# The last three value products of a wide place, done at the end of its own step instead of inside the next one

## The chip, the cores and the metric

The kernel runs on one core of one Trainium2 chip. The metric is the device time of one execution in microseconds, the median of three runs. The engines are called as in the profile: PE is TensorE (PEld its weight loads), DVE is VectorE, ACT is ScalarE, POOL is GpSimd, SP is the engine that issues the DMAs.

## The reference, cut to what matters

A block of a transformer: half a feed-forward layer, attention, half a feed-forward layer, each with a residual. The attention keeps, in every row, only the 205 largest rotated scores (all of them in the first rows), and the softmax runs over those that are kept.

```python
qr = apply_rope(q, cos, sin); kr = apply_rope(k, cos, sin)        # 32 heads, 8 key heads, 2048 rows
draft = jnp.einsum('bhqd,bhkd->bhqk', qr, kr) + causal
_, draft_indices = jax.lax.top_k(draft, num_remain)               # num_remain = 2048 - int(2048 * 0.9)
mask = mask.at[b_idx, h_idx, s_idx, draft_indices].set(0.0)
scores = jnp.einsum('bhqd,bhkd->bhqk', qr, kr) / np.sqrt(HD) + mask
out = jnp.einsum('bhqk,bhkd->bhqd', jax.nn.softmax(scores, -1), v)
```

## The kernel before, in words

The program has three phases, one after the other: the first feed-forward half with the projections (phase_a), the attention (phase_b), and the output projection with the second feed-forward half (phase_c). The change is in phase_b, on PE alone.

**Places.** phase_b works through 128 places. A place is one key head (a group of four query heads) and one tile of 128 query rows; the tile with index i needs i + 1 key blocks of 128 columns. Even groups take the tiles upwards (1 to 16 blocks), odd groups downwards (16 to 1), so the widths run 1 to 16, 16 to 1, and so on, four times. NARROW is 8. A place with more than eight blocks is called wide here; there are 64, in four runs of sixteen: 9, 10, ... 16, 16, ... 10, 9 blocks.

**What is done for a place.** PE computes its scores, a head at a time (`scores`, L850 to L856; a head of a wide place has two chunks, one PSUM slot each). DVE copies them out of PSUM (`evacuate`, L1136). ACT counts signs against a threshold three times (`sign`, L983), POOL corrects the threshold in between, DVE shifts the scores (L1148), makes keys (L1161) and finds the nearest eight (L1163), chooses the exact threshold (`choose`), and writes a mask (L1277). Whether the choice held is a verdict: DVE writes `bad`, PE adds it over the rows (`flags`, the product L921), DVE reads it (`read_flag`, L1181), and, if a row failed, searches anew (`fall_back`). After that DVE releases the place with a memset (`go`, L1317). Then PE does the place's T units: per key block two score products transposed, four mask products (`weights`, L869, L871, L875), ACT takes the exponential into pT (L992), and PE multiplies pT with the values into PSUM bank 6 (`values`, L903, float32, two matmul records each). When the last value product of a place is done, ACT copies bank 6 out (`turned`, L1007), which frees it for the next place, and PE turns the copy back (`turn_back`, L913).

**Steps.** The engines run the same steps, with the work of several places in each. The step that does the T units of place p (here "the step of p") also computes on PE the scores of heads 1, 2 and 3 of place p + 3 (here score 1, score 2, score 3) and head 0 of place p + 4 (score 0'). Their positions among the units are fixed by the shares R_AT and NEXT_R_AT: with ten blocks score 2 comes after the second unit, with eleven to fourteen after the third, with fifteen and sixteen after the fourth. Score 1 comes first in the step, except with sixteen blocks, where it follows the first unit. After all units of p comes the verdict's product of place p + 1. All of this is one order on PE, written out by hand, and each engine works strictly in its own order.

**The value products.** They lag three units behind: after the units' number n, the value product n - 3 is done. So the last three value products of a place are done in the next step, one behind each of its first three units, and the first value product of the next place comes behind its fourth unit, when `turned` has freed bank 6.

**Waits that matter here.** The first unit of a place waits for all four masks and for `go`. A unit waits until the exponential of the unit two before it is done (two PSUM banks): the third unit waits for the first's exponential. ACT begins a step with four sign counts of its own (against `tiny`, for the place after p) and takes the first exponential behind them. DVE begins a step with the evacuation of score 0' of the step before and then waits for these four counts (L1152). Score 2's first chunk waits until DVE has evacuated score 1's first chunk, which DVE does after L1152 and the keys and the maximum of one head; score 3 waits in the same way one head later.

```python
weights(p, kb)
seen += 1
values(blocks_before[p] + kb - LAG)
if seen == min(LAG, blocks[p]):
    values(blocks_before[p] - 1)
```

Of the kernel before, what the change touches and what calls it, by code (L numbers as in the profile page):

```python
# [650 lines left out]
N = len(PLACE)  # L651
# [12 lines left out]
NARROW = TILES // 2  # L664
# [4 lines left out]
def phase_b(nc, b, dram):  # L669
# [3 lines left out]
    blocks = [i + 1 for i in tile_of]  # L673
    searched = [i > 0 for i in tile_of]
    chosen = [sum(searched[:p]) for p in range(N + 1)]
    blocks_before = [sum(blocks[:p]) for p in range(N + 1)]
# [3 lines left out]
    def here(p):  # L680
        return 0 <= p < N

    def searching(p):
        return here(p) and searched[p]
# [29 lines left out]
    def spread(events, n):  # L714

        at = [[] for _ in range(n + 1)]
        for f, e in events:
            at[math.ceil(f * n) if e[0] == "F" else int(f * n)].append(e)
        return at

    with ExitStack() as ctx:
# [58 lines left out]
        with nc.Block() as block:  # L780
# [52 lines left out]
            def _(pe):  # L833
                done_pv = [0]

                def scores(p, h):
                    if h == 0:
                        pe.wait_ge(qload[p % QS], 16 * 7 * (p // QS + 1))
                        if p % TILES == 0:
                            pe.wait_ge(kload[group[p] % 2], 16 * 7 * (group[p] // 2 + 1))  # L840
                    for c in range(chunks[p]):
                        n = chunk_no[p, h, c]
                        if n >= 2:
                            pe.wait_ge(sm["evac"], n - 1)
                        w = min(CHUNK, width[p] - c * CHUNK)
                        for j in range(0, w, BANK):
                            wj = min(BANK, w - j)
                            col = c * CHUNK + j
                            diag = col + wj == width[p]
                            nc.tensor.matmul(r_slot(n)[:, j:j + wj], q_sb[:, p % QS, 0, h, :],  # L850
                                             k_sb[:, group[p] % 2, 0, col:col + wj], start=True, stop=False)
                            last = nc.tensor.matmul(r_slot(n)[:, j:j + wj], q_sb[0:K1, p % QS, 1, h, :],  # L852
                                                    k_sb[0:K1, group[p] % 2, 1, col:col + wj], start=False, stop=not diag)
                            if diag:
                                last = nc.tensor.matmul(r_slot(n)[:, j + wj - P:j + wj], b.eye16[:, :],  # L855
                                                        b.future16[:, :], start=False, stop=True)  # L856
                        last.then_inc(sm["rs"], 1)

                def weights(p, kb):

                    n = unit_no["T", p, kb]
                    if kb == 0:
                        pe.wait_ge(sm["mask"], REP * (p + 1))
                        pe.wait_ge(sm["go"], p + 1)
                        pe.wait_ge(sm["ex"], unit_no["M", p, 0] + 1)
                    if n >= 2:
                        pe.wait_ge(sm["ex"], n - 1)
                    bank, cols = 4 + n % 2, slice(kb * P, (kb + 1) * P)
                    nc.tensor.matmul(psum[:, bank, :], k_sb[:, group[p] % 2, 0, cols],  # L869
                                     q_sb[:, p % QS, 0, :, :].rearrange("p h n -> p (h n)"), start=True, stop=False)  # L870
                    nc.tensor.matmul(psum[:, bank, :], k_sb[0:ONES_AT + PARTS_OF_MAX, group[p] % 2, 1, cols],  # L871
                                     q_sb[0:ONES_AT + PARTS_OF_MAX, p % QS, 1, :, :].rearrange("p h n -> p (h n)"),
                                     start=False, stop=False)
                    for h in range(REP):
                        last = nc.tensor.matmul(psum[:, bank, h * P:(h + 1) * P], mk[:, p % 2, h, cols], b.eye16[:, :],  # L875
                                                start=False, stop=(h == REP - 1))
                    last.then_inc(sm["st"], 1)

                def maxima(p):

                    n = unit_no["M", p, 0]
                    pe.wait_ge(sm["mf"], p + 1)
                    if n >= 2:
                        pe.wait_ge(sm["ex"], n - 1)
                    for h in range(REP):
                        last = nc.tensor.matmul(psum[0:ONES_AT + PARTS_OF_MAX, 4 + n % 2, h * P:(h + 1) * P],
                                                mm[:, p % 2, h, :], b.eye16_minus[:, :], start=True, stop=True)
                    last.then_inc(sm["st"], 1)

                def values(upto):  # L890

                    while done_pv[0] <= upto:
                        n = done_pv[0]
                        done_pv[0] += 1
                        p = max(q for q in range(N) if blocks_before[q] <= n)
                        kb = n - blocks_before[p]
                        pe.wait_ge(sm["ex"], unit_no["T", p, kb] + 1)
                        if kb == 0:
                            if p % TILES == 0:
                                pe.wait_ge(vload[group[p] % 2], 16 * (group[p] // 2 + 1))  # L900
                            if p:
                                pe.wait_ge(sm["ot"], p)
                        nc.tensor.matmul(psum[0:VP, 6, :], v_sb[:, group[p] % 2, kb, :], pT[:, n % PTS, :],  # L903
                                         start=(kb == 0), stop=(kb == blocks[p] - 1)).then_inc(sm["pv"], 1)
# [12 lines left out]
                def flags(p):  # L917
                    if p >= 2:
                        pe.wait_ge(sm["norm"], p - 1)
                    pe.wait_ge(sm["bad"], chosen[p + 1])  # L920
                    nc.tensor.matmul(psum[:, 7, FLAGS:FLAGS + REP], b.ones16[:, :], bad[:, p % 2, :],  # L921
                                     start=True, stop=True).then_inc(sm["flagged"], 1)
# [3 lines left out]
                for j in range(-2, N + 2):  # L926
                    todo = units[j]
                    events = []
                    if here(j + 2):
                        events += [(f, ("R", j + 2, h + 1)) for h, f in enumerate(R_AT)]  # L930
                    if searching(j):
                        events.append((FLAG_AT, ("F", j, 0)))
                    if here(j + 3):
                        events.append((NEXT_R_AT, ("R", j + 3, 0)))
                    at = spread(events, len(todo))
                    seen, back = 0, not here(j - 2)
                    held = None
                    for n in range(len(todo) + 1):
                        for kind, p, h in at[n]:
                            if kind == "R":  # L940
                                scores(p, h)
                            elif back:
                                flags(p)
                            else:
                                held = p
                        if n == len(todo):
                            break
                        kind, p, kb = todo[n]
                        if kind == "M":
                            maxima(p)  # L950
                            continue
# [5 lines that stand above are left out]
                        if not back and seen == min(LAG + 2, blocks[p]):  # L957
                            turn_back(j - 2)
                            back = True
                            if held is not None:  # L960
                                flags(held)
                    if j == N:
                        values(blocks_before[N] - 1)
                    if j == N + 1:
                        turn_back(N - 1)

# [402 lines left out]
```

## Time and profile before

| what | value |
|---|---|
| median of three runs | 4169.12 us (4164.02 to 4169.69) |
| the profiled execution's own time | 4167.25 us |
| its span, first to last instruction | 4165.5 us |
| PE busy | 3328.5 us (80%) |
| DVE busy | 3184.1 us (76%) |
| ACT busy | 2684.5 us (64%) |
| POOL busy | 1282.4 us (31%) |
| mean granted clock of TensorE | 0.907 of full speed |

Busy time is an average over three phases with different limits; what one step of phase_b costs is read from the timeline of that step. In timeline rows the first number is the start in microseconds from the beginning of the span, the second the length; behind them stand engine, line, operation, tiles written and read, the shape, the count of instructions merged into the row, and in brackets how long the engine had been idle and what ended it. A granted clock of 1.0 is 2.4 GHz and 0.5 is 1.2 GHz.

### The profile page before, as it was taken

To read this page: it belongs to the slowest core of one execution; us is meant where nothing else is said; L and a number is where in the kernel's file an instruction comes from. 1 tells how busy PE (TensorE), PEld (TensorE's weight loads), DVE (VectorE), ACT (ScalarE), POOL (GpSimd) and SP (SyncE) were. 2 spreads that over 40 slices of the span, in tenths; PEclk is the share of its full clock that TensorE was granted. 3 is DMA by queue.
4 is the path that set the end of the run, shared out by engine and by line. 5 is a ranking of instruction groups with operands and counts; after the bars stand their busy time and mean duration, and the time that the engine had idled before them with its cause. 6 is when DMAs were issued, how large, how long until landed. Compare 5 with 4: busy or idle time off the path is not lost. (4 is left out here: it accounts for less than half of the span.)

```text
span 4165.5 us, 54025 instructions
## 1 busy us (share of the span) xinstructions
PE 3328.5 (80%) x15624; PEld 1554.3 (37%) x15864; DVE 3184.1 (76%) x6410; ACT 2684.5 (64%) x4577; POOL 1282.4 (31%) x3980
## 2 busy tenths in 40 slices
PE   6999947887688777886876688888777888887997
PEld 3444423333233333332333233333333333333444
DVE  4666759888888798887887888888688898883333
ACT  1222228888588688886886788888688888882111
POOL 1222224322133543222344332333443223341000
PEclk9999968999899889998997899999879999998998
DMA  3111220000010110000001000010110000002221
GB/s 115 65 64 64 79 58 17 11 9 9 7 21 15 25 27 12 9 8 15 16 20 35 12 10 10 10 21 12 24 30 13 10 7 10 13 16 95 76 76 46
DMA packets 221736, 123.85 MB, mean 30 GB/s; under 512 B 188164, under 2 KB 206852, under 8 KB 221316
## 3 DMA queue, kind: packets, MB, share of 16 engines
q1 hardware_dynamic: 221316, 119.36, 10.2%
q8 instruction: 128, 2.10, 0.2%
q14 instruction: 292, 2.39, 0.2%
HBM read 76.28 MB, written 42.99 MB: 29 GB/s over the span
## 5 line engine op out<-in xcount | busy, mean ns | idle before, releaser
L903 PE MATMUL banks<-pT,v_sb 128*65 128x512 f32 x2176 | 1177.8, 625 | 26.5 <-ACT oT L1007 25.1
L992 ACT ACTIVATE pT<-banks 128x512 f32<-128x512 f32 x1088 | 635.6, 592 | 503.1 <-PE banks L875 495.8
L850 PE MATMUL banks<-k_sb,q_sb 128*128 128x512 bf16 (+3 forms) x1188 | 470.1, 396 | 336.6 <-DVE sc L1136 298.8
L1136 DVE TENSOR_SCALAR_CACHE_REDUCE sc<-banks 128x1024 f32<-128x1024 f32 (+7 forms) x768 | 673.9, 903 | 41.5 <-PE banks L855 30.0
L1163 DVE MAX8 near<-keys 128x8 f32<-128x256 f32 (+14 forms) x480 | 653.5, 1361 | 16.5
L983 ACT ACTIVATE junk<-sc,t_all 128x256 fp8e4<-128x256 f32 (+14 forms) x480 | 599.4, 1249 | 34.2 <-DVE sc L1136 32.4
L983 ACT ACTIVATE junk<-sc,tt 128x256 fp8e4<-128x256 f32 (+14 forms) x480 | 597.0, 1246 | 4.1 <-POOL tt L1047 4.1
L983 ACT ACTIVATE junk<-sc,tiny 128x256 fp8e4<-128x256 f32 (+14 forms) x480 | 595.3, 1246 | 0.9 <-DVE sc L1148 0.8
L852 PE MATMUL banks<-k_sb,q_sb 96*128 96x512 bf16 (+3 forms) x1280 | 497.1, 399 | 89.6 <-DVE sc L1136 84.4
L869 PE MATMUL banks<-q_sb,k_sb 128*128 128x512 bf16 x940 | 380.8, 405 | 175.3 <-DVE mk L1277 85.4
L875 PEld LDWEIGHTS banks<-eye,mk 128*128 128x128 bf16 x4352 | 356.2, 102 | 294.9 <-issue 61.6
L871 PE MATMUL banks<-q_sb,k_sb 99*128 99x512 bf16 x1088 | 440.1, 404 | 19.3 <-DVE mk L1277 8.8
L875 PE MATMUL banks<-eye,mk 128*128 128x128 bf16 x4352 | 445.0, 227 | 0.0
L850 PEld LDWEIGHTS banks<-k_sb,q_sb 128*128 128x128 bf16 x1280 | 137.2, 107 | 699.9 <-DVE sc L1136 480.5
L1161 DVE TENSOR_SCALAR keys<-sc,flip 128x256 int32<-128x256 int32 (+14 forms) x480 | 394.5, 822 | 4.5 <-DVE flip L1154 0.3
L1148 DVE TENSOR_SCALAR sc<-sc,tt 128x256 f32<-128x256 f32 (+14 forms) x480 | 360.4, 814 | 29.9 <-POOL tt L1068 29.8
L372 PE MATMUL banks<-wqkv,a_xT 128*128 128x512 f32 x768 | 359.1, 615 | 18.8 <-ACT a_xT L171 18.8
L1277 DVE TENSOR_SCALAR mk<-sc,dk 128x256 bf16<-128x256 f32 (+14 forms) x480 | 370.6, 814 | 0.0
L1044 POOL TENSOR_SCALAR dd<-sgn,tab 128x4 f32<-128x4 f32 x120 | 84.2, 702 | 745.3 <-ACT junk L983 745.2
L1057 POOL TENSOR_SCALAR pw_b<-sgn,tab 128x4 f32<-128x4 f32 x120 | 37.6, 313 | 773.2 <-ACT junk L983 766.4
L869 PEld LDWEIGHTS banks<-q_sb,k_sb 128*128 128x128 bf16 x1088 | 113.1, 104 | 409.5 <-issue 162.8
L903 PEld LDWEIGHTS banks<-pT,v_sb 128*65 128x65 f32 x2176 | 227.1, 146 | 41.2 <-issue 32.3
(230 smaller groups left out, 4342.7 us busy)
## 6 DMA issues: line engine op xcount, KB each, us to landing
q_sb<-scratch_qk SPq DMA_DIRECT2D x896, 32.0 KB, 1.9
scratch_qk<-parts SPq DMA_DIRECT2D x16, 960.0 KB, 3.7
a_x<-in_x SPq DMA_DIRECT2D x16, 512.0 KB, 4.3
scratch_x<-a_x SPq DMA_DIRECT2D x16, 512.0 KB, 3.0
scratch_attn<-o_sb SPq DMA_DIRECT2D x128, 64.0 KB, 1.6
c_xn<-scratch_attn SPq DMA_DIRECT2D x16, 512.0 KB, 3.6
c_x<-scratch_x SPq DMA_DIRECT2D x16, 512.0 KB, 4.5
out<-c_x SPq DMA_DIRECT2D x16, 512.0 KB, 2.6
```

The costliest lines, as they stand in the source:

```text
L850: nc.tensor.matmul(r_slot(n)[:, j:j + wj], q_sb[:, p % QS, 0, h, :], k_sb[:, group[p] % 2, 0, col:col + wj], start=True, stop=False)
L852: last = nc.tensor.matmul(r_slot(n)[:, j:j + wj], q_sb[0:K1, p % QS, 1, h, :], k_sb[0:K1, group[p] % 2, 1, col:col + wj], start=False, sto ...
L869: nc.tensor.matmul(psum[:, bank, :], k_sb[:, group[p] % 2, 0, cols], q_sb[:, p % QS, 0, :, :].rearrange("p h n -> p (h n)"), start=True, s ...
L871: nc.tensor.matmul(psum[:, bank, :], k_sb[0:ONES_AT + PARTS_OF_MAX, group[p] % 2, 1, cols], q_sb[0:ONES_AT + PARTS_OF_MAX, p % QS, 1, :, : ...
L875: last = nc.tensor.matmul(psum[:, bank, h * P:(h + 1) * P], mk[:, p % 2, h, cols], b.eye16[:, :], start=False, stop=(h == REP - 1))
L903: nc.tensor.matmul(psum[0:VP, 6, :], v_sb[:, group[p] % 2, kb, :], pT[:, n % PTS, :], start=(kb == 0), stop=(kb == blocks[p] - 1)).then_in ...
L983: nc.scalar.activation(junk[:, n % 2, 0:w], s, ACT.Sign, bias=bias, scale=scale, accum_out=into, saturate=False)\
L992: nc.scalar.activation(pT[:, tn % PTS, :], psum[:, 4 + n % 2, :], ACT.Exp, scale=SCALE)\
L1136: v.tensor_scalar(sc[:, p % SCS, h, c * CHUNK:c * CHUNK + w], r_slot(n)[:, 0:w], 0.0, None, ALU.add, ALU.max, accum_out=mx[:, p % 4, c, h: ...
L1161: link(v.tensor_scalar(z.bitcast(I32), sc[:, p % SCS, h, 0:width[p]].bitcast(I32), 2, flip[:, h:h + 1], ALU.logical_shift_right, ALU.bitwi ...
L1163: v.max(near[:, h, :], z).then_inc(sm["key"], 1)
L1277: v.tensor_scalar(mk[:, p % 2, h, 0:width[p]], sc[:, p % SCS, h, 0:width[p]], low, MASKED, ALU.is_lt, ALU.mult).then_inc(sm["mask"], 1)
```

## The change

At the end of a step, behind the verdict's product, the value products that are still due are done at once when the place whose units the step has done is wide. Before, this was done only at the end of the last place of all. `values` itself is not changed: it does whatever is still due, in order, and waits for each exponential. So for the 64 wide places the last three value products move from behind the first three units of the next step to the end of their own step. Narrow places keep the old order.

```diff
-                    if j == N:
-                        values(blocks_before[N] - 1)
+                    if j == N or here(j - 1) and blocks[j - 1] > NARROW:
+                        values(blocks_before[j] - 1)
                     if j == N + 1:
                         turn_back(N - 1)
```

## Rows read from the trace of the kernel before

**Rows 1.** The page, part 1: busy time, share of span, instructions.

```profile
PE 3328.5 (80%) x15624; PEld 1554.3 (37%) x15864; DVE 3184.1 (76%) x6410; ACT 2684.5 (64%) x4577; POOL 1282.4 (31%) x3980
```

**Rows 2.** The waits: who waited for whom, us in total, times, longest.

```profile
PE banks L850 <- DVE sc L1136: 298.8, 104, 18.8
...
DVE dirn L1152 <- ACT junk L983: 203.0, 97, 4.2
```

**Rows 3.** Timeline, all engines: start of the upward thirteen-block step.

```profile
2503.00 1.08 ACT L992 ACTIVATE pT<-banks 128x512 f32<-128x512 f32 x2
...
2503.74 0.18 PE L921 MATMUL banks<-bad,ones 128*128 128x4 bf16 x1 [0.36 <-DVE o_sb L1286]
...
2507.69 0.06 DVE L1317 MEMSET fb<- 128x1 f32 x1
...
2508.95 0.61 PE L850 MATMUL banks<-k_sb,q_sb 128*128 128x512 bf16 x1 [5.04 <-DVE sc L1136]
...
2512.45 0.63 PE L869 MATMUL banks<-q_sb,k_sb 128*128 128x512 bf16 x1
...
2513.07 0.23 DVE L1152 TENSOR_SCALAR dirn<-sgn,tab 128x4 int32<-128x4 f32 x1 [3.03 <-ACT junk L983]
...
2513.73 1.14 PE L903 MATMUL banks<-pT,v_sb 128*65 128x512 f32 x2
2513.97 0.60 ACT L992 ACTIVATE pT<-banks 128x512 f32<-128x512 f32 x1 [0.93 <-PE banks L875]
...
2515.37 1.02 PE L903 MATMUL banks<-pT,v_sb 128*65 128x512 f32 x2
...
2516.23 0.38 PE L869 MATMUL banks<-q_sb,k_sb 128*128 128x512 bf16 x1
...
2516.71 1.21 DVE L1136 TENSOR_SCALAR_CACHE_REDUCE sc<-banks 128x1024 f32<-128x1024 f32 x1
...
2516.89 1.02 PE L903 MATMUL banks<-pT,v_sb 128*65 128x512 f32 x2
...
2517.98 0.39 PE L850 MATMUL banks<-k_sb,q_sb 128*128 128x512 bf16 x1
```

**Rows 4.** Timeline of PE around score 2 of the upward fourteen-block step.

```profile
2551.92 1.02 PE L903 MATMUL banks<-pT,v_sb 128*65 128x512 f32 x2
...
2555.26 0.61 PE L850 MATMUL banks<-k_sb,q_sb 128*128 128x512 bf16 x1 [2.31 <-DVE sc L1136]
```

**Rows 5.** Windows from score 2 to score 3, thirteen and fourteen blocks: busy, PEclk.

```profile
2517.98:2523.39 5.41, 5.31 (x30) 2.41 (x30) 5.38 (x7) 4.53 (x7) 0.00 (x0) 1.00 0.00 0
2555.26:2563.37 8.11, 8.11 (x38) 3.50 (x39) 8.04 (x10) 4.48 (x9) 0.00 (x0) 0.81 0.00 0
```

**Rows 6.** Timeline of PE: first matmul after three other waits.

```profile
2419.96 0.39 PE L850 MATMUL banks<-k_sb,q_sb 128*128 128x512 bf16 x1 [2.00 <-DVE sc L1136]
...
2831.38 0.58 PE L869 MATMUL banks<-q_sb,k_sb 128*128 128x512 bf16 x1 [2.00 <-DVE mk L1277]
...
3614.24 0.38 PE L869 MATMUL banks<-q_sb,k_sb 128*128 128x512 bf16 x1 [2.90 <-issue]
```

**Rows 7.** Timeline of DVE and PE, downward thirteen-block step: evacuation, then score 2.

```profile
2777.61 1.21 DVE L1136 TENSOR_SCALAR_CACHE_REDUCE sc<-banks 128x1024 f32<-128x1024 f32 x1
...
2779.93 0.38 PE L850 MATMUL banks<-k_sb,q_sb 128*128 128x512 bf16 x1
```

**Rows 8.** Timeline of ACT, downward nine-block step.

```profile
2892.80 0.59 ACT L1007 ACTIVATE oT<-banks 65x512 f32<-65x512 f32 x1 [1.11 <-PE banks L903]
```

**Rows 9.** Timeline of PE, a step that begins behind a new search on DVE.

```profile
1052.34 0.59 PE L869 MATMUL banks<-q_sb,k_sb 128*128 128x512 bf16 x1 [23.09 <-issue]
...
1053.57 1.92 PE L903 MATMUL banks<-pT,v_sb 128*65 128x512 f32 x2
```

**Rows 10.** Windows: the same second sixteen-block step in two runs of places.

```profile
2656.90:2695.80 38.90, 33.78 (x170) 14.89 (x172) 31.95 (x46) 31.28 (x43) 11.01 (x29) 0.91 0.04 9
3438.50:3476.00 37.50, 32.46 (x169) 14.28 (x171) 31.94 (x46) 31.24 (x43) 11.08 (x29) 0.95 0.04 9
```

## The prediction, made before the change was run

> **What bounds the kernel now.** First the page: PE, DVE and ACT are busy 80, 76 and 64% [rows 1], so no engine is full and the waits decide. The list of waits then shows that the engines wait for each other in a ring: DVE waits for ACT's sign counts at the start of nearly every step (203 us) and PE for DVE's evacuations (298.8 us) [rows 2]. The timeline of one wide step shows the ring [rows 3]. The verdict's product is at 2503.74 and the last exponentials end at 2504.08. ACT then makes its sign counts, and DVE, which has waited 3.03 us for them, starts at 2513.07. One head of keys later it evacuates the first chunk of score 1, 2516.71 + 1.21 = 2517.92, and PE starts score 2 at 2517.98, 0.06 us later. From score 2 on PE is packed to the end of the step: 5.31 of 5.41 us in the window up to score 3 [rows 5]. So the step's length is: last exponentials, four counts, the first part of DVE's work, score 2, PE's packed rest. What PE does between the verdict and score 2 has spare time.
>
> That spare time now lies mostly ahead of the first work of the step. PE waits 5.04 us for score 1, because DVE reads the verdict, finishes the masks, releases the place (2507.69) and evacuates first [rows 3]. The matmul behind the wait lasts 0.61 us and that of the first unit 0.63, where score 2's last 0.39: the granted clock is at its lower level, 1.2 GHz, after the wait, and at 2.4 GHz when score 2 comes. The low clock here is paid out of spare time. Three value products fill the rest: they start at 2513.73, 2515.37 and 2516.89, the last ending at about 2517.9, when score 2 becomes free.
>
> **The change part by part.** *The products themselves.* None is added or removed. Units with a value product repeat every 1.52 us at full clock (2515.37 to 2516.89), and the unit itself takes 0.66 of it (2516.23 to 2516.89), so a value product takes 0.86 and three take 2.6 us. At the end of the step two of the three exponentials are done or nearly so (2504.08 against 2503.74), so the products run from about 2503.9 to 2506.5, inside PE's wait to 2508.95. They cost nothing there, and if the cover were gone they would cost 2.6 us a step. In fifteen- and sixteen-block steps the last exponential stands behind a sign count of about 1.9 us; an end at about 2.8 us after the verdict is still ahead of the release. No DMA, no count and no other queue moves. Behind the new waits of PE only score 1 or the first unit is queued. In steps of at most eleven blocks downwards, where score 1 needs no wait, it slips by 2.6 us and the first unit by 0.2 to 0.5; that unit's exponential waits for ACT's counts anyway, so I take nothing.
>
> *What is gained at the start of the next step.* PE has 2.6 us less to do before score 2. Where score 2 waits for DVE to the tenth of a microsecond, as above, the gain is nothing: PE only waits longer. The first two units are done sooner, the third still waits for the first exponential, which ACT makes behind its four counts (2513.97), and score 2 still waits to 2517.92. Where PE comes late to score 2 it gains what it is late: in the downward thirteen-block step the evacuation ends at 2777.61 + 1.21 = 2778.82 and score 2 starts at 2779.93, so 1.1 us [rows 7].
>
> *Where the idle time goes, and the clock.* In the thirteen-block step the 5.04 us ahead of score 1 become 2.4. Score 1 takes 3.5 us at the lower clock (2508.95 to 2512.45), so 1.8 to 2.0 at the higher one, and two units 1.3; they end at about 2512.3; the third unit runs from about 2513.7, when the first exponential is there, to 2514.4; then PE waits until 2517.98, 3.6 us. The wait moves from ahead of work with spare time to directly ahead of work with none. What a wait there does, the fourteen-block step shows today: PE finishes its third value product, waits 2.31 us, and score 2's matmul then lasts 0.61 instead of 0.39 us [rows 4]; from score 2 to score 3 the mean granted clock is 0.81 and the stretch takes 8.11 us, against 5.41 at clock 1.00 in the thirteen-block step, which has one unit fewer [rows 5]. 8.11 - 5.41 - 1.52 = 1.2 us is the price of one fall of the clock ahead of score 2. It is not certain that the clock falls: after a wait of 2.00 us it had not in the ten-block step (0.39) and had in the downward eleven-block step (0.58), and once it had not after 2.90 us (0.38) [rows 6]. Bounds of the price: nothing, by that row, and 1.2 + 1.4 = 2.6 us, since the same sixteen-block step takes 38.9 us at mean clock 0.91 and 37.5 at 0.95 [rows 10], 1.4 us for a low stretch twice as long. I take 1.2, the one row with the wait at this very place, and expect a fall in each of these steps, since the waits become 3.1 to 5 us, longer than the 2.31 that sufficed (with fifteen and sixteen blocks two of about 2 us, close together).
>
> The Trainium skill, page "TensorE: Matmul & The Clock Gate", section "HAM oscillation", gives the price of throttled time as that time times (1 - 1.2/2.4). By it the fourteen-block stretch (8.11 x 0.19 x 2 = 3.1 us at half clock) would cost an estimated 1.5 us, where the row shows 1.2, some of it lost in a wait for score 2's second chunk; the sum below would be about 10 us higher. The row decides.
>
> **The sum**, over the 64 steps:
> - Thirty steps with score 2 (or the first value product just before it) on DVE's or ACT's time now: upward ten to thirteen blocks (16 steps), upward fifteen and the first sixteen (8), two of the second sixteen, downward twelve (4). 30 x 1.2 = +36.0.
> - Eleven steps in which PE is late now: downward fourteen and thirteen (8, at about 0.9 us, [rows 7] being one), three others late by 1.3 to 2.4 (5.0 together). Gain 7.2 + 5.0, and four of the thirty above are late by 0.5 to 1.1 (3.3 together): -15.5. The clock can fall in the eleven too: 11 x 1.2 = +13.2. Together -2.3.
> - Downward ten, nine and the eight behind it: `turned` waits for the third value product, 1.11 us in the nine-block step [rows 8], about 0.5 and 0.3 in the others; the products now come long before. 4 x 1.9 = -7.6.
> - Three steps behind a new search, where PE waits 23.09 us and its first value product then takes 1.92 us at low clock [rows 9]: about 1.7 us each, -5.
> - Downward eleven: the first long wait falls behind the second unit, covered mostly by `turned`: +0.4 x 4 = +1.6. Upward fourteen: the clock falls there already, 0.
>
> 36.0 - 2.3 - 7.6 - 5 + 1.6 = +22.7 us. Against the profiled execution's own time: 4167.25 + 22.7 = 4190; the median of the runs shown is 1.9 us above that execution, so 4192 us.
>
> **The rivals.**
> - *The clock stays up* (ends on the other side). If PE's waits ahead of score 2, broken as they are by the third unit, don't lower the clock, only the gains are left: -15.5 - 7.6 - 5 = -28 us, 4141. For it: the 2.90 us wait without a fall. Against it: 2.31 us sufficed at this place in all four fourteen-block steps. It decides from the point at which fewer than about half of the 41 steps fall: 41 x 1.2 x 0.57 = 28.
> - *The clock falls ahead of score 1 as now, and then not again.* The wait there stays at 1.6 to 2.7 us, and one of 2.00 us was enough once [rows 6]. Then score 1 and two units fill the time up to the third unit at low clock, as today, and the wait before score 2 shrinks. With this in half of the steps the sum is 24.6 + 0.8 - 28 = about -3 us, 4166: no change.
> - *The low clock lasts twice as long*, at 2.6 us a fall in the thirty: 30 x 1.4 = 42 us more, 4234. For it: after PE's waits of 4 to 5 us ahead of score 1 it lasts so long in about half of the steps ([rows 10], first row). Against it: from score 2 on PE is packed, as after the fourteen-block wait.
>
> **How the numbers follow.** Forecast (falls in most or all of the steps, 4178 to 4212) 0.5; half of them 0.2; clock up 0.2; long falls 0.1. The likeliest gives 4192. The range 4150 to 4220 leaves out the lower part of the clock-up case and most of the long falls, 2 in 10. About 0.2% (8.3 us) is what a measurement of this kernel can tell from no change: slower than 4177.5 has 0.5 and 0.1 less a little, 0.58; within 4160.8 to 4177.5, 0.21; faster, 0.21. For slower alone the range would be 4180 to 4215.
>
> **What would show it.** In the profile after: three value products behind each wide verdict's product and none behind the first three units; the wait ahead of score 1 near 2.4 us in the thirteen-block step, and a new one of 3 us and more ahead of score 2, with first matmuls of 0.6 us behind it; score 2 starting as long after the verdict as before; the stretch from score 2 to score 3 near 6.6 us instead of 5.41 at a mean clock near 0.8. `turned` no longer waiting for L903 in the downward steps, and those steps shorter by 0.3 to 1.1. The prediction is wrong if the matmuls of score 2 still last 0.39 us in most upward steps, or if score 2 comes earlier there, which would mean that DVE's start depends on PE's early units after all.

## The result, and the profile after

The changed kernel takes 4220.76 us (median of 4 runs, 4216.94 to 4226.68) against 4166.69 of the kernel before (4 runs, 4164.02 to 4169.69): a ratio of 1.0131, 95% interval 1.0113 to 1.0148. It is slower by 54 us where +23 was forecast, 0.8 us above the upper end of the range. The profiled run took 4216.94 us, 49.7 more than that of before; its span is 4215.2 us and its mean granted clock 0.902.

The page's part 1. PE is busy 46 us longer than in [rows 1], with the same products to do; but 240 of its 15864 records are missing from the trace of before, so how much of the 46 is the clock cannot be read here. DVE, ACT and POOL are busy as long as before to within 1%:

```profile
PE 3374.4 (80%) x15864; PEld 1563.9 (37%) x15864; DVE 3186.8 (76%) x6410; ACT 2677.2 (64%) x4577; POOL 1292.6 (31%) x3980
```

The waits (us in total, times, longest). PE's wait for DVE's evacuations has grown by 60 us and by 34 times against [rows 2]; DVE's wait for ACT's counts has grown by 11 us. The third line, PE's units waiting for exponentials, was 40.6 us before, and the fourth, the value products waiting for `turned`, 25.1:

```profile
PE banks L850 <- DVE sc L1136: 358.9, 138, 21.1
...
DVE dirn L1152 <- ACT junk L983: 213.8, 96, 4.6
...
PE banks L869 <- ACT pT L992: 117.0, 59, 5.5
...
PE banks L903 <- ACT oT L1007: 53.1, 40, 2.2
```

The timeline of the same upward thirteen-block step as in [rows 3], around the verdict and up to score 2:

```profile
2532.05 1.08 ACT L992 ACTIVATE pT<-banks 128x512 f32<-128x512 f32 x2
2532.26 0.17 PE L921 MATMUL banks<-bad,ones 128*128 128x4 bf16 x1
2532.29 2.77 PE L903 MATMUL banks<-pT,v_sb 128*65 128x512 f32 x6
...
2536.87 0.39 PE L850 MATMUL banks<-k_sb,q_sb 128*128 128x512 bf16 x1 [1.81 <-DVE sc L1136]
...
2542.12 0.23 DVE L1152 TENSOR_SCALAR dirn<-sgn,tab 128x4 int32<-128x4 f32 x1 [4.16 <-ACT junk L983]
...
2542.62 0.39 PE L869 MATMUL banks<-q_sb,k_sb 128*128 128x512 bf16 x1 [2.19 <-ACT pT L992]
...
2545.76 1.21 DVE L1136 TENSOR_SCALAR_CACHE_REDUCE sc<-banks 128x1024 f32<-128x1024 f32 x1
...
2547.03 0.61 PE L850 MATMUL banks<-k_sb,q_sb 128*128 128x512 bf16 x1 [3.35 <-DVE sc L1136]
```

The three value products (six records, 2.77 us) stand behind the verdict's product, where they are hidden. The wait ahead of score 1 is 1.81 us instead of 5.04, and its first matmul lasts 0.39, so the clock is up. The idle time has moved on: 2.19 us ahead of the third unit, 3.35 us ahead of score 2. DVE's evacuation ends at 2545.76 + 1.21 = 2546.97, score 2 starts 0.06 us later, as before, and its first matmul now lasts 0.61: the clock is at its lower level when the packed part of the step begins. In this step it was so over the whole wait ahead of score 2, as the window shows (its columns are told below), so it had fallen by the end of the third unit:

```profile
2543.68:2547.03 3.35, 0.00 (x1) 0.00 (x1) 3.32 (x5) 3.35 (x5) 1.48 (x6) 0.50 0.02 7
```

Windows from score 2 to score 3 of the thirteen-block step in two runs of places (length; PE, PEld, DVE, ACT, POOL busy; PEclk):

```profile
2547.03:2555.18 8.15, 8.15 (x29) 3.31 (x30) 8.08 (x10) 3.69 (x7) 0.00 (x0) 0.61 0.00 0
3342.24:3348.77 6.53, 6.53 (x30) 2.80 (x30) 6.50 (x9) 3.16 (x7) 0.00 (x0) 0.77 0.00 0
```

Before, the stretch took 5.41 us at clock 1.00 [rows 5]. The forecast was 6.6 us at about 0.8. The second row is that; the first has the clock at its lower level for 8.15 x (1 - 0.61) x 2 = 6.4 us. The second row costs 1.1 us against before, the first 2.74.

Every step can be measured from the weight load of its verdict's product (L921) to the next such load. The table sums the difference, after minus before, over the steps of each kind, beside what the terms of the prediction's sum give for the same steps:

| steps | forecast, us | measured, us |
|---|---|---|
| upward 10 to 13, downward 12 (20 steps) | 24.0 - 3.3 = +20.7 | +40.1 |
| upward 15, both 16, downward 15 (16 steps) | 12.0 + 3.6 - 5 - 5 = +5.6 | +11.7 |
| downward 14 and 13 (8) | 9.6 - 7.2 = +2.4 | +5.4 |
| upward 14 (4) | 0 | +3.5 |
| downward 11 (4) | +1.6 | +1.7 |
| downward 10, 9 and the 8 behind them (12) | -7.6 | -11.4 |
| sum | +22.7 | +51.0 |

Two thirds of what is missing, 19 of 28 us, lie in the first line.

### The profile page after: what moved, and what is told of

Same layout as the page of the kernel before. It is cut to its first block and busy times, and to the rows that moved or that the text cites. A ratio compares the mean times of both kernels' runs of the same rounds, so it can differ in the third digit from the quotient of the medians.

```text
span 4215.2 us, 54265 instructions
## 1 busy us (share of the span) xinstructions
PE 3374.4 (80%) x15864; PEld 1563.9 (37%) x15864; DVE 3186.8 (76%) x6410; ACT 2677.2 (64%) x4577; POOL 1292.6 (31%) x3980
## 5 line engine op out<-in xcount | busy, mean ns | idle before, releaser
L903 PE MATMUL banks<-pT,v_sb 128*65 128x512 f32 x2176 | 1145.9, 624 | 54.0 <-ACT oT L1007 53.1
L850 PE MATMUL banks<-k_sb,q_sb 128*128 128x512 bf16 (+3 forms) x1280 | 508.8, 398 | 395.1 <-DVE sc L1136 358.9
L869 PE MATMUL banks<-q_sb,k_sb 128*128 128x512 bf16 x1088 | 446.9, 411 | 206.3 <-ACT pT L992 117.0
```

## The experiments

Two theories stood against each other. The clock: the change lets PE run dry just ahead of score 2, its clock falls there, and PE's packed rest of the step runs at 1.2 GHz for a while. The order: three products more at the end of a step, and the new places of the waits, hold up something behind them, whatever the clock does. Each expectation says what the theories make of its run. Times are medians, ratios go against the kernel before run on the same chip, and "steps" are the sums of the table above, made from each run's trace.

**Filling PE's waits.** The changed order with products of ones that nobody reads, in the waits that the change has made; nothing is left out. The tables give their number by the blocks of the step, negative for the downward ones.

```diff
+AHEAD_OF_SCORE_2 = {10: 20, 11: 12, 12: 12, 13: 12, 14: 14, -14: 12, -13: 12, -12: 12}
+AHEAD_OF_THIRD = {16: 7}
+AHEAD_OF_VALUES = {15: 8, 16: 8, -15: 8}
...
+                def keep_busy(n):
+                    for _ in range(n):
+                        nc.tensor.matmul(psum[:, 7, 272:400], b.ones[:, :], b.ones[:, :], start=True, stop=True)
...
+                                if h == 2 and filled(j):
+                                    keep_busy(AHEAD_OF_SCORE_2.get(key(j), 0))
                                 scores(p, h)
...
+                        if kb == 2 and filled(j):
+                            keep_busy(AHEAD_OF_THIRD.get(key(j), 0))
                         weights(p, kb)
                         seen += 1
+                        if seen == 4 and filled(j):
+                            keep_busy(AHEAD_OF_VALUES.get(key(j), 0))
```

> The changed order is kept whole; PE gets matmuls of ones into an unused corner of a PSUM bank in the waits that the change made: ahead of score 2 (10 to 14 blocks upwards, 14 to 12 downwards), ahead of the third unit with 16 blocks, ahead of the first value product with 15 and 16. Nothing reads their result. Theory 1, the clock: the loss is only that TensorE's granted clock falls in the new waits and is low when score 2 comes; with PE busy in them the first matmuls of score 2 last 0.39 us, the loss of about 51 us over the steps goes, the gains of the late steps stay: 4130 to 4165 us. Theory 2, the order: PE, bound to its order, loses time because the three products and their exponentials now stand where they stand, and the clock is only a companion: 4215 us or more, the added matmuls only costing.

Measured: 4148.03 us (5 runs, 4143.39 to 4154.7), ratio 0.9954 (0.994 to 0.9968): 73 us below the changed kernel and below the kernel before too. The timeline of PE and PEld in the same thirteen-block step, and the window from score 2 to score 3 (in this kernel the lines behind L921 are moved: `scores` is L853, `values` L906, `keep_busy` L928):

```profile
2506.70 2.90 PE L928 MATMUL banks<-ones 128*128 128x128 f32 x24
2510.03 0.10 PEld L853 LDWEIGHTS banks<-k_sb,q_sb 128*128 128x128 bf16 x1 [0.62 <-DVE sc L1155]
...
2510.26 0.38 PE L855 MATMUL banks<-k_sb,q_sb 96*128 96x512 bf16 x1 [0.66 <-DVE sc L1155]
```

```profile
2510.26:2515.44 5.18, 5.08 (x29) 2.30 (x28) 5.14 (x7) 3.37 (x7) 0.00 (x0) 1.00 0.00 0
```

The trace lacks the record of score 2's first matmul, whose weights are loaded at 2510.03. Twelve useless products (24 records, 2.90 us) leave about 0.4 us of wait up to there, the next matmul on record lasts 0.38, and the clock is 1.00. Counted from 2510.03 the stretch takes 5.4 us, as before the change, where the changed kernel needed 8.15. The first line of the table goes from +40.1 to +4.5, the sum from +51.0 to -24.0. The time lies in the range of the clock's theory (4130 to 4165). The order is the same, so the order's theory falls: it had the time at 4215 or more. What is left in the first line is the ten-block steps (+6.5, the others together -2.0), where a wait of some 2 us behind score 2, for `turned`, was not filled.

**Fewer products moved.** One or two of the three are done at the end of the step, the rest where they were. The diff is that of one of three; for two of three the 3 is a 2.

```diff
-                        values(blocks_before[j] - 1)
+                        values(blocks_before[j] - (1 if j == N else 3))
```

> Only the first of the three products is moved to the end of its step. Theory 1, the clock: the wait ahead of score 2 grows by at most 0.9 us and stays below 2 us in most upward steps, so the clock hardly falls there: 4158 to 4178 us, no loss that can be told. Theory 2, the order: each product moved costs its share, a third of 51 us: about 4184 us.

> The first two of the three products are moved. Theory 1, the clock: the wait ahead of score 2 comes to about 2 to 2.9 us, at the edge, so the clock falls in about half of the steps: 4180 to 4205 us, and the loss sits in those steps whose score 2 begins with matmuls of 0.6 us and in no others. Theory 2, the order: two thirds of 51 us, about 4201 us, spread evenly over the upward steps.

Measured: one of three 4158.27 us (10 runs, 4149.24 to 4164.59), ratio 0.998 (0.997 to 0.9991); two of three 4171.65 us (10 runs, 4160.25 to 4180.07), ratio 1.0005 (0.9995 to 1.0015). Two of three is below what either theory gave (4180 to 4205 and 4201); one of three is at the lower edge of the clock's range (4158 to 4178) and well below the order's 4184. The steps say why the clock's theory missed: with two of three the waits ahead of score 2 are 2.2 to 2.7 us in the eleven- and thirteen-block steps, and the clock falls after some of them alone. The eleven-block steps, after 2.2 to 2.3 us, have first matmuls of 0.39 and cost +0.1 in all; the ten-block steps, after 3.7 us, 0.61 and +8.0. The timeline of PE, the thirteen-block steps of two runs of places:

```profile
1711.62 0.39 PE L850 MATMUL banks<-k_sb,q_sb 128*128 128x512 bf16 x1 [2.26 <-DVE sc L1136]
...
2522.89 0.61 PE L850 MATMUL banks<-k_sb,q_sb 128*128 128x512 bf16 x1 [2.71 <-DVE sc L1136]
```

So the cost is not proportional to the products moved, it sets in: -6.7, +1.7 and +51.0 us of steps for one, two and three. The gains of the late steps, by contrast, are had with the first product already (downward 14 and 13: -6.0, -7.7, +5.4).

**Only the last steps of a downward run.** The move for the places of eleven, ten and nine blocks in downward order alone.

```diff
-                    if j == N or here(j - 1) and blocks[j - 1] > NARROW:
+                    if j == N or here(j) and blocks[j] < blocks[j - 1] and NARROW < blocks[j - 1] <= NARROW + 3:
```

> The products are moved only for the places of 11, 10 and 9 blocks on the way down, so that only the steps of 10, 9 and 8 blocks behind them begin without them. Both theories: these steps were shorter by 0.5, 0.9 and up to 2.1 us in the changed kernel because bank 6 is copied out sooner; nothing else is touched, so 8 to 12 us less than before, 4155 to 4160 us, faster than before by 0.2 to 0.3%. If these gains came from the clock's state carried over from the steps ahead, they would not show here: 4167 us.

Measured: 4162.68 us (11 runs, 4159.09 to 4167.73), ratio 0.9991 (0.9982 to 1.0), some 3 us above what was expected; steps -6.0. The interval reaches 1, so the gain is read from the steps. The gain that the prediction's term for `turned` names is there without the rest of the change, though some of it went to the clock: the eight-block steps gained 2.1 us in one run of places and lost 0.3 in three.

**The kernel before, with products that add zero.** In the order of before, twelve float32 products with a zero operand, into the value accumulators, stand where the change puts the three value products: PE's time ahead of score 1 is filled, nothing is moved.

```diff
+                def keep_busy(n):
+                    for _ in range(n):
+                        nc.tensor.matmul(psum[0:VP, 6, 0:P], zeros[:, :], b.ones[:, :], start=False, stop=False)
...
+                    elif here(j - 1) and blocks[j - 1] > NARROW:
+                        keep_busy(12)
```

> The order of before, no product moved; behind the verdict's product of every wide step PE does twelve float32 products with a stationary operand of zeros, 2.6 us like the three value products, that add nothing to bank 6. They lie in PE's wait ahead of score 1 and keep its clock up there. Theory 1, the clock: score 1 and the first units then run at the higher clock and end sooner, PE waits longer ahead of score 2, by about 2 us, and the clock falls there in some steps, while the steps whose score 2 was late get shorter: upward steps of ten to thirteen blocks longer by up to 2 us where the first matmul of score 2 lasts 0.6 us, downward fifteen to thirteen shorter by about 1 us, in all 4155 to 4190 us with both signs visible by step. Theory 2, the order of the products: nothing is moved, so no step changes by more than 0.3 us and the time stays at 4167 us.

Measured: 4142.53 us (4 runs, 4138.42 to 4148.3), ratio 0.9938 (0.9923 to 0.9954), steps -21.6: below the range of the clock's theory, whose forecast left out that the upward fourteen-block steps (-3.6) and the downward ten to eight (-12.2) would gain too. The order's theory, no step changed by more than 0.3 us, fails. Both signs are there. With the clock up earlier, score 1 and the first units end sooner, and in the ten-block steps PE waits longer ahead of score 2, as in the changed kernel; the clock falls there and three of these four steps cost 2.0 to 2.1 us, the fourth 1.6. Timeline and windows of PE from score 2 to score 3 in two of them:

```profile
792.60 0.39 PE L851 MATMUL banks<-k_sb,q_sb 128*128 128x512 bf16 x1 [3.59 <-DVE sc L1144]
792.83 0.38 PE L853 MATMUL banks<-k_sb,q_sb 96*128 96x512 bf16 x1
793.04 0.59 PE L851 MATMUL banks<-k_sb,q_sb 128*128 128x512 bf16 x1
...
1606.15 0.61 PE L851 MATMUL banks<-k_sb,q_sb 128*128 128x512 bf16 x1 [3.58 <-DVE sc L1144]
```

```profile
792.60:800.21 7.61, 6.37 (x26) 2.85 (x27) 7.54 (x10) 3.66 (x5) 0.00 (x0) 0.78 0.00 0
1606.15:1614.18 8.03, 7.69 (x25) 3.08 (x26) 7.55 (x10) 3.65 (x5) 0.00 (x0) 0.62 0.00 1
```

After the same wait the clock fell once two matmuls behind it and once ahead of the first: 0.78 and 0.62. With nothing moved, a wait at this place costs what it costs in the changed kernel.

**The kernel before, with its own falls filled.** Products of ones ahead of score 2 in the upward fourteen-block steps, and ahead of the third unit in the downward ten, nine and eight.

```diff
+AHEAD_OF_SCORE_2 = {14: 9}
+AHEAD_OF_THIRD = {-10: 15, -9: 9, -8: 7}
+AHEAD_OF_VALUES = {}
```

> The order of before, with the matmuls of ones only in the waits of before behind which the clock falls ahead of work without spare time: ahead of score 2 with fourteen blocks upwards, ahead of the third unit with ten, nine and eight blocks downwards. Theory 1: only these steps gain, 0.8 us with fourteen blocks and up to 1 us in the others, 4 to 10 us in all: 4157 to 4163 us. Theory 3, that the added matmuls alone make the gain of the filled kernel and the moved products add nothing: 4148 us as there.

Measured: 4155.65 us (10 runs, 4146.95 to 4159.21), ratio 0.9973 (0.9963 to 0.9982), steps -13.2. That is 1.4 us below the first theory's range and not the 4148 of the third. Not only the filled steps moved: the upward fifteen-block steps became 0.6 to 0.7 us longer each, which neither theory had. The fourteen-block steps give the price of one fall of the kernel before without the prediction's subtraction of windows: -5.3 us over four, 1.3 each, where 1.2 was worked out.

**Half the filling, and the first of the two new waits alone.** The changed order with half of the products; then with products ahead of the third unit only, so that the wait of some 2.2 us there is gone and the one ahead of score 2 stays.

```diff
-AHEAD_OF_SCORE_2 = {10: 20, 11: 12, 12: 12, 13: 12, 14: 14, -14: 12, -13: 12, -12: 12}
+AHEAD_OF_SCORE_2 = {10: 10, 11: 6, 12: 6, 13: 6, 14: 7, -14: 6, -13: 6, -12: 6}
-AHEAD_OF_THIRD = {16: 7}
-AHEAD_OF_VALUES = {15: 8, 16: 8, -15: 8}
+AHEAD_OF_THIRD = {16: 3}
+AHEAD_OF_VALUES = {15: 4, 16: 4, -15: 4}
```

```diff
+AHEAD_OF_SCORE_2 = {}
+AHEAD_OF_THIRD = {11: 8, 12: 8, 13: 8, 14: 9, -14: 2, -13: 2, -12: 4}
+AHEAD_OF_VALUES = {}
```

> The filled kernel with half of the added matmuls, so that waits of about 2 us stay ahead of score 2. Theory 1, the clock: after waits of that length it fell in some steps and in others not, so the time lies between: 4155 to 4185 us, the loss in the steps with long first matmuls alone. Theory 2, the order: as the changed kernel or above, 4215 us and more.

> The changed order, with matmuls of ones (read by nobody) ahead of the third unit alone, in the steps of 11 to 14 blocks upwards and 14 to 12 downwards, where the changed kernel waits 0.5 to 2.6 us at that place; the wait of about 3.4 us ahead of score 2 stays as it is. Theory 1 (the two new waits together set how early the clock falls, and an early fall is a long one): the clock still falls ahead of score 2, first matmul 0.61 us, but only 3.0 to 3.4 us of low clock lie behind score 2 instead of the 5 to 6 seen in most of these steps, the stretch from score 2 to score 3 costs 1.2 to 1.5 us instead of 2 to 2.9, some 20 us less in all: 4192 to 4206 us. Theory 2 (the wait ahead of score 2 alone decides over fall and length): nothing changes, 4215 to 4224 us. Theory 3 (without the first wait the second one no longer makes the clock fall): first matmuls of 0.39 us and 4175 to 4185 us.

Measured, half: 4157.77 us (10 runs, 4153.41 to 4162.59), ratio 0.998 (0.9971 to 0.9989), steps -16.4. The waits of 1.8 to 2.0 us that are left ahead of score 2 in the upward eleven- to thirteen-block steps let the clock fall in one of the twelve; the ten-block steps, with 3.2 to 3.4 us left, still cost +7.4: in two of them the clock falls ahead of score 2, in the other two only some 5 us behind it. The time lies in the range of the clock's theory (4155 to 4185).

Measured, first wait alone: 4220.76 us (4 runs, 4217.56 to 4233.52), ratio 1.0131 (1.011 to 1.0152), steps +51.3: the time of the changed kernel, as the second theory had it. The first theory, that the two waits together make the low stretch long, fails for the whole. The upward twelve- and thirteen-block steps come to +13.9 instead of +19.5, but others are longer by as much, the ten-block steps, which the edit does not touch, by 2.8. In the second of the thirteen-block steps the stretch from score 2 to score 3, 7.83 us at clock 0.64 in the changed kernel, becomes 6.54 at 0.77, with the fall still there and the same wait of 3.57 us in all four thirteen-block steps:

```profile
1726.29 0.61 PE L853 MATMUL banks<-k_sb,q_sb 128*128 128x512 bf16 x1 [3.57 <-DVE sc L1155]
```

```profile
1726.29:1732.83 6.54, 6.54 (x30) 2.82 (x30) 6.51 (x9) 3.16 (x7) 0.00 (x0) 0.77 0.01 3
```

**All waits filled.** The first experiment, and also ahead of the first value product with ten blocks, and in the downward steps of eleven to eight.

```diff
-AHEAD_OF_THIRD = {16: 7}
-AHEAD_OF_VALUES = {15: 8, 16: 8, -15: 8}
+AHEAD_OF_THIRD = {16: 7, -11: 7, -10: 20, -9: 12, -8: 9}
+AHEAD_OF_VALUES = {10: 7, 15: 8, 16: 8, -15: 8, -11: 4}
```

> The changed order with the added matmuls also in the waits that were still open in the filled kernel: ahead of the first value product in the upward ten-block and downward eleven-block steps, and ahead of the third unit in the downward eleven-, ten-, nine- and eight-block steps. Theory 1, the clock: the upward ten-block steps lose their 1.6 us (6.5 us in all) and the downward ten- to eight-block steps gain another 0.5 us and more: 4132 to 4144 us. If what is left in the filled kernel is due to the order: 4148 us.

Measured: 4129.93 us (4 runs, 4126.61 to 4131.06), ratio 0.9909 (0.9894 to 0.9924), the best of all: 36 us below the kernel before and 91 below the changed one, at a mean granted clock of 0.938. The ten-block steps are at +0.1 now, the downward ten, nine and eight at -19.5 together. PE is busy 99 us longer than in [rows 1], and DVE, ACT and POOL do what they did:

```profile
PE 3427.2 (83%) x17293; PEld 1717.9 (42%) x17552; DVE 3181.6 (77%) x6410; ACT 2674.9 (65%) x4577; POOL 1294.4 (31%) x3980
```

No run fills all the waits in the order of before. There the products that add zero took 24 us and the filled falls 11, so whether the moved products add anything to what filling alone can give is not shown.

## Why the prediction was right in direction and wrong in size

*The ring of waits: right.* DVE's start still hangs on ACT's counts (2542.12 behind a wait of 4.16 us), and score 2 starts 0.06 us after its evacuation. Score 2 starts 14.77 us after the verdict's product in all four upward thirteen-block steps; before, it was 14.76 in two and 14.2 in two. So it came no earlier in them, as forecast. That it comes 0.3 to 0.6 us later in six of the eight twelve- and thirteen-block steps is not a later score 2: the verdict's product, from which this is counted, comes earlier. Counted along the ring, from the end of the last exponentials (2504.08 before, 2533.13 after), score 2 starts after 13.9 us in all the upward thirteen-block steps of both kernels; in the twelve-block steps, where it had been late, it comes 0.2 to 1.1 us earlier.

*The products at the end of the step: right.* They take 2.77 us (2.6 forecast) inside a wait that was 5.04 and is 1.81 (2.4 forecast).

*The fall of the clock ahead of score 2: right.* The waits there were forecast at 3.1 us and more and are 2.9 to 5.3 us in the upward ten- to thirteen-block steps; all sixteen have first matmuls of 0.61 us, as have the downward twelve. That filling these waits takes back 35.6 of the 40.1 us, with the order left as it is, shows that the clock is the cause.

*The price of one fall, 1.2 us: the step that failed.* It is the price of a low stretch of about 3 us behind score 2. Four of the twenty steps have that (3.0 to 3.2 us of low clock behind score 2; the stretch to score 3 longer by 1.1 to 1.5 us, 1.3 on average), as have three of the downward thirteens (3.4 us), and there the sum holds: downward thirteen measured +0.4 in each of these three, forecast 1.2 - 0.9 = +0.3. In fifteen of the twenty the clock stays at 1.2 GHz for 5.2 to 6.3 us behind score 2, and the stretch is longer by 2.5 us on average (2.0 to 3.0); in the last, 4.3 us and 2.1. So the third rival was what happened in three quarters of these steps, with the 2.6 us that it named. I had given it 0.1, because from score 2 on PE is packed as after the wait in [rows 4]; the packed rest did not keep the low stretch short. Its full sum, 4234, was not reached, mainly because the ten fifteen- and sixteen-block steps of the same term came to +12.1 us for 12.0 forecast. That agreement is luck: five of the ten cost 2.0 to 2.6 us each and the other five 0.0 to 0.4.

The Trainium skill, page "TensorE: Matmul & The Clock Gate", section "HAM oscillation", puts the price at the throttled time times (1 - 1.2/2.4). For the two windows of the result, 6.4 us and 6.53 x 0.23 x 2 = 3.0 us at the lower level, that gives an estimated 3.2 and 1.5 us, where the rows show 2.7 and 1.1. The rule fits within half a microsecond, and what the prediction had wrong was not the price of a microsecond of low clock but how many there would be.

*Why the low stretch is twice as long: open in part.* The length of the wait does not settle it: waits ahead of score 2 that differ by less than 0.1 us were followed by either length (the zero-product run's two ten-block steps). What goes with the length is when the clock fell. Here are the wait ahead of score 2 and the stretch to score 3 in two upward eleven-block steps of the changed kernel:

```profile
823.67:826.85 3.18, 0.00 (x2) 0.01 (x1) 3.15 (x5) 3.18 (x5) 1.58 (x6) 0.89 0.01 3
826.85:834.72 7.87, 7.87 (x30) 3.36 (x30) 7.80 (x10) 3.88 (x8) 0.00 (x0) 0.61 0.00 1
1652.80:1655.97 3.17, 0.00 (x0) 0.00 (x1) 3.14 (x5) 3.17 (x5) 1.57 (x6) 0.94 0.00 0
1655.97:1662.32 6.35, 6.35 (x29) 2.89 (x30) 6.32 (x9) 3.14 (x7) 0.00 (x0) 0.76 0.01 3
```

In the first the clock is low for the last 0.7 us of the wait (3.18 x 0.11 x 2) and for 6.1 us behind it, in the second for the last 0.4 us and for 3.0. It is so in all sixteen steps of ten to twelve blocks upwards and twelve downwards: in two the clock falls 0.2 and 0.4 us ahead of score 2, and 3.2 and 3.0 us of low clock lie behind it; in fourteen it falls 0.7 to 2.6 us ahead, and 4.3 to 6.1 us lie behind. In the fourteen-block step of before [rows 4] it fell 0.3 us ahead, in the three others like it 0.1 us ahead or at score 2. So the row that set the price was one of a late fall. In the four thirteen-block steps the clock falls at or just ahead of the third unit, and 3.0 us lie behind score 2 in two of them, 5.6 and 6.3 in the others; with the first wait filled it falls 0.3 to 0.4 us ahead of score 2 in all four, and 3.0 to 3.1 us lie behind, though the sum over all steps stayed. What sets the moment of the fall is not shown.

*The gains.* The downward ten, nine and eight gave 11.4 us for 7.6 forecast: `turned` no longer waits (no bracket in the timeline of ACT in the downward nine-block step, [rows 8] before), and three of the four eight-block steps also lost a fall of the clock that they had had before, and came to -2.1 us each:

```profile
2930.84 0.58 ACT L1007 ACTIVATE oT<-banks 65x512 f32<-65x512 f32 x1
```

The late steps gained what they were late, as the downward thirteen shows (the step of [rows 7]: score 2 11.74 us after the verdict's product, 12.77 before), and lost it again to the clock where the low stretch was long: downward fourteen +5.3. The six steps among the sixteens and downward fifteens in which I had three late and three behind a new search were forecast at -6.4 us and came to -0.4: behind a search the low-clock value product of [rows 9] is gone, but in one of these three steps, and in two of the three late ones, the clock falls ahead of score 2. Upward fourteen, costed at nothing because the clock fell there already, cost 3.5: its low stretch became longer too.

*The other rivals.* The clock did not stay up: none of the sixteen upward ten- to thirteen-block steps was without a fall. The second rival, a fall at score 1 and then none, did not happen in those sixteen, where the first matmuls of score 1 last 0.39. It did in five other steps. In the second upward fifteen-block step the clock is 0.66 over 1794.70:1799.70, the 5 us from score 1 on, and 1.00 from score 2 on (1804.45:1810.12). This step, the third upward fifteen and the last upward sixteen, which were forecast at 1.2 us each, came to 0.0; the last downward thirteen and fifteen came to -1.2 and -1.9.

## What to carry to other kernels

Work that is moved out of an engine's slack leaves its idle time somewhere else; on TensorE look where the idle time comes to lie, because a wait directly ahead of a packed stretch is paid twice, by the wait and by a lower clock in the work behind it, and the same wait ahead of work with slack is free. Price such a fall by the longest low stretch that the trace shows behind a wait, not by one row at one place, unless something in the row tells why it was short: look in the wait itself for the moment at which the clock fell. Where the wait cannot go, matmuls whose result nobody reads, cut to end just ahead of the release, can pay for themselves.

## What the runs showed of the hardware that was not expected

- Matmuls that nobody needs (17293 records with all waits filled, 15864 in the changed kernel) can stand in a faster kernel: in the changed order the kernel is then 0.9% faster than before, and the other engines are as busy as before to within 1%. In the order of before, products that add zero made it 0.6% faster with nothing moved.
- Whether the clock falls is not given by the wait's length alone: in the kernel before it fell after 2.31 us ahead of score 2 [rows 4], and with two of three products moved it did not in an eleven-block step; with three, it had not fallen at the first matmul after 3.17 us in the downward thirteen, where the second then lasted 0.63:

```profile
826.86 0.39 PE L850 MATMUL banks<-k_sb,q_sb 128*128 128x512 bf16 x1 [2.31 <-DVE sc L1136]
```

```profile
2815.76 0.39 PE L850 MATMUL banks<-k_sb,q_sb 128*128 128x512 bf16 x1 [3.17 <-DVE sc L1136]
2816.25 0.63 PE L850 MATMUL banks<-k_sb,q_sb 128*128 128x512 bf16 x1
```

- The same step in four runs of places, with waits equal to 0.1 us, can cost +1.2, -0.1, +0.9 and +1.2 us (upward eleven of the changed kernel); 6.1, 3.0, 5.6 and 6.0 us of low clock lie behind score 2 in them.
